# Delta stage: merge products of 64 result rows in pairs, and second mask copy on ScalarE

### What is the reference?

```python
def step(St, inp):
    q_t, k_t, v_t, g_t, b_t = inp
    St = St * jnp.exp(g_t)[..., None, None]
    v_old = jnp.einsum('bhk,bhkv->bhv', k_t, St)
    delta = (v_t - v_old) * b_t[..., None]
    St = St + k_t[..., None] * delta[:, :, None, :]
    o = jnp.einsum('bhk,bhkv->bhv', q_t, St)
    return (St, o)
```

### What does the change do?

`v` and `y` of levels 1 and 2 write the result of even units to PSUM partitions 0 to 63 and that of odd units to 64 to 127, at the same columns; level 0 issues two products of 64 result rows in place of one of 128. `X` and `X64` hold odd units in partitions 64 to 127 (the other half stays zero), so that `V[h]` can hold two units one above the other. The mask of level 1 goes away, its copy becomes a plain one of 128 x 256 on ScalarE, and so does that of level 2 (64 x 512 before). `a_mid` becomes four pieces of 32 x 128, `a_last` two of 64 x 256, `xa` four transposes and `xb` six, each of 32 x 128.

```diff
+        def every(h, side):
+            return slice(h * HU + side, (h + 1) * HU, 2)
+        def rows_of(side, first, n=32):
+            return slice(HALF * side + first, HALF * side + first + n)
+        def sides(h, s):
+            return pI[h][:].rearrange("p u j -> p (u j)")[:, 0:HU // 2 * HALF].rearrange(
+                "p (u m s) -> p u m s", u=HU // 2, s=s)
+        def flat_sides(h):
+            return pI[h][:].rearrange("p u j -> p (u j)")[:, 0:HU // 2 * HALF].rearrange("p (u s) -> p u s", s=HALF)
 # ScalarE
-            def m_last(at, h):
-                act.wait_ge(s_Vp[h], 3 * at.H + 3)
-                act.activation(V[h][0:HALF], pairs(h, HALF)[0:HALF, :, 0], ACT.Copy).then_inc(s_V[h], 1)
             def a_last(at, h):
-                act.activation(Y[at.s][0:HALF, half(h), HALF:], pairs(h, HALF)[0:HALF, :, 0],
-                               ACT.Copy).then_inc(s_merged[h], 1)
+                ps = flat_sides(h)
+                act.activation(Y[at.s][0:HALF, every(h, 0), HALF:], ps[0:HALF], ACT.Copy)
+                act.activation(Y[at.s][0:HALF, every(h, 1), HALF:], ps[HALF:], ACT.Copy).then_inc(s_merged[h], 1)
             def m(at, lh):
-                if lh >= 4:
-                    m_last(at, lh - 4)
+                l, h = divmod(lh, 2)
+                if l:
+                    act.wait_ge(s_Vp[h], 3 * at.H + l + 1)
+                    act.activation(V[h][:, 0:HU // 2], flat_sides(h), ACT.Copy).then_inc(s_V[h], 1)
             def a_mid(at, h):
-                act.activation(Y[at.s][0:32, half(h), 32:64], ps[0:32, :, 0], ACT.Copy)
-                act.activation(Y[at.s][64:96, half(h), 96:], ps[32:64, :, 1], ACT.Copy).then_inc(s_merged[h], 1)
+                for side in range(2):
+                    act.activation(Y[at.s][0:32, every(h, side), 32:64], ps[rows_of(side, 0), :, 0], ACT.Copy)
+                    last = act.activation(Y[at.s][64:96, every(h, side), 96:], ps[rows_of(side, 32), :, 1], ACT.Copy)
+                last.then_inc(s_merged[h], 1)
 # VectorE
             def m(at, lh):
-                if l == 2:
+                if l:
                     return
             def xa(at, h):
-                dve.transpose(X[0:32, half(h), 0:32], Y[at.s][0:32, half(h), 0:32])
-                dve.transpose(X[32:64, half(h), 32:64], Y[at.s][64:96, half(h), 64:96]).then_inc(s_xa[h], 1)
+                for side in range(2):
+                    us = every(h, side)
+                    dve.transpose(X[rows_of(side, 0), us, 0:32], Y[at.s][0:32, us, 0:32])
+                    last = dve.transpose(X[rows_of(side, 32), us, 32:64], Y[at.s][64:96, us, 64:96])
+                last.then_inc(s_xa[h], 1)
...
 # TensorE, v
+                    if l:
+                        mm = pe.matmul(sides(h, s)[rows_of(u % 2, 0, HALF), u // 2], above(g, l), right,
+                                       start=True, stop=True)
+                    else:
+                        for side in range(2):
+                            to = rows_of(side, 0, HALF)
+                            mm = pe.matmul(pairs(h, s)[to, u], nl[:, g, to], right, start=True, stop=True)
 # TensorE, y
+                    if l:
+                        mm = pe.matmul(flat_sides(h)[rows_of(u % 2, 0, HALF), u // 2], (X, X64)[l - 1][:, g],
+                                       V[h][:, u // 2], start=True, stop=True)
+                    else:
+                        for side in range(2):
+                            to = rows_of(side, 0, HALF)
+                            mm = pe.matmul(pairs(h, s)[to, u].rearrange("p m s -> p (m s)"), X16[:, g, to], V[h][:, u],
+                                           start=True, stop=True)
```

More of the change, by code:

```diff
@@ L561, in above @@
         def above(g, l):
-            first = (0, 32, 0)[l]
-            return nl[:, g, first:first + (P if l == 0 else HALF)]
+            first = (None, 32, 0)[l]
+            return nl[:, g, first:first + HALF]
         def flat(t):
@@ L1049, in m @@
                 l, h = divmod(lh, 2)
-                if l == 2:
+                if l:
                     return
                 s = MERGE[l]
[L1053 to L1057, removed]
+                dve.wait_ge(s_Vp[h], 3 * at.H + 1)
+                mask = k.c(C_LEVEL, HALF).rearrange("p (m s) -> p m s", s=s)
+                dve.tensor_tensor(V[h][:].rearrange("p u (m s) -> p u m s", s=s), pairs(h, s), over(mask, 1, HU),
+                                  ALU.mult).then_inc(s_V[h], 1)
             def a(at, lh):
@@ L1070, in xa @@
                 dve.wait_ge(s_merged[h], 3 * at.H + 1)
-                dve.transpose(X[0:32, half(h), 0:32], Y[at.s][0:32, half(h), 0:32])
-                dve.transpose(X[32:64, half(h), 32:64], Y[at.s][64:96, half(h), 64:96]).then_inc(s_xa[h], 1)
+                for side in range(2):
[3 more added lines that the diff above has]
+                last.then_inc(s_xa[h], 1)
             def xb(at, h):
                 dve.wait_ge(s_merged[h], 3 * at.H + 2)
-                dve.transpose(X64[32:64, half(h), 0:32], Y[at.s][0:32, half(h), 0:32])
-                dve.transpose(X64[0:32, half(h), 32:64], Y[at.s][32:64, half(h), 32:64])
-                dve.transpose(X64[0:32, half(h), 0:32], Y[at.s][0:32, half(h), 32:64]).then_inc(s_xb[h], 1)
+                for side in range(2):
+                    us = every(h, side)
+                    dve.transpose(X64[rows_of(side, 32), us, 0:32], Y[at.s][0:32, us, 0:32])
+                    dve.transpose(X64[rows_of(side, 0), us, 32:64], Y[at.s][32:64, us, 32:64])
+                    last = dve.transpose(X64[rows_of(side, 0), us, 0:32], Y[at.s][0:32, us, 32:64])
+                last.then_inc(s_xb[h], 1)
             def rhs_(at, c):
@@ L1196, in v @@
                     pe.wait_ge(s_zero, N_ZERO)
-                rows = slice(0, HALF if l else P)
                 for u in range(HU):
                     g = h * HU + u
-                    mm = pe.matmul(pairs(h, s)[rows, u], above(g, l), odd(Y[at.s][:, g:g + 1], s)[:, 0],
-                                   start=True, stop=True)
+                    right = odd(Y[at.s][:, g:g + 1], s)[:, 0]
+                    if l:
[5 more added lines that the diff above has]
+                            mm = pe.matmul(pairs(h, s)[to, u], nl[:, g, to], right, start=True, stop=True)
                 mm.then_inc(s_Vp[h], 1)
@@ L1215, in y @@
                     pe.wait_ge((s_xa if l == 1 else s_xb)[h], at.H + 1)
-                left, rows = (X16, X, X64)[l], slice(0, HALF if l else P)
                 for u in range(HU):
-                    mm = pe.matmul(pairs(h, s)[rows, u].rearrange("p m s -> p (m s)"), left[:, h * HU + u], V[h][:, u],
-                                   start=True, stop=True)
+                    g = h * HU + u
+                    if l:
+                        mm = pe.matmul(flat_sides(h)[rows_of(u % 2, 0, HALF), u // 2], (X, X64)[l - 1][:, g],
+                                       V[h][:, u // 2], start=True, stop=True)
+                    else:
+                        for side in range(2):
+                            to = rows_of(side, 0, HALF)
+                            mm = pe.matmul(pairs(h, s)[to, u].rearrange("p m s -> p (m s)"), X16[:, g, to], V[h][:, u],
+                                           start=True, stop=True)
                 mm.then_inc(s_Yp[h], 1)
```

2 lines of the change are left out of this document (1 added, 1 removed).

### Where does the old version spend its time?

How to read it: one execution, slowest core, us unless ns; L and a number is a source line. 1 busy time by engine, 2 the same in 40 slices (tenths; PEclk the granted TensorE clock), 3 DMA queues, 4 the chain that set the end, 5 groups by cost and what they waited for, 6 DMA issues and landing times. The chain is left out here.

```text
span 1700.3 us, 28667 instructions
## 1 busy us (share of the span) xinstructions
PE 1587.0 (93%) x9280; PEld 1168.9 (69%) x9280; DVE 1216.5 (72%) x2565; ACT 860.2 (51%) x2367; POOL 908.4 (53%) x1101
## 2 busy tenths in 40 slices
PE   2689999999999999999999999999899899997997
PEld 2368778777787777877778777777655455555675
DVE  5679888898897978989788788894354354434445
ACT  1646757667576675766757667572311123341121
POOL 1647668686676866768668686672400112231332
PEclk8889999999999999999999999999999977778999
DMA  1120220201202012020120201200021360000413
GB/s 51 60 67 10 59 55 20 62 14 55 59 16 62 14 55 61 14 62 14 54 61 14 62 15 53 49 8 12 1 81 38 130 232 1 1 1 10 147 53 109
DMA packets 128642, 82.58 MB, mean 49 GB/s; under 512 B 92304, under 2 KB 110992, under 8 KB 128368
## 3 DMA queue, kind: packets, MB, share of 16 engines
q1 hardware_dynamic: 125152, 73.52, 15.4%
q0 software_dynamic: 2256, 6.18, 1.0%
q10 hardware_dynamic: 1088, 1.05, 0.2%
HBM read 62.97 MB, written 17.74 MB: 47 GB/s over the span
## 5 line engine op out<-in xcount | busy, mean ns | idle before, releaser
L926 DVE SCALAR_TENSOR_TENSOR dr_acc<-dr_raw,dr_wh,dr_acc 128x512 f32<-128x512 f32 x384 | 363.5, 960 | 46.1 <-ACT dr_acc L792 42.1
L1138 PE MATMUL dr_pp<-xnT,dr_wh 128*128 128x512 f32 x512 | 243.5, 609 | 6.0 <-DMA dr_wh<-in_w_head 5.4
L1138 PEld LDWEIGHTS dr_pp<-xnT,dr_wh 128*128 128x128 f32 x512 | 93.1, 194 | 88.6 <-issue 72.1
L1218 PEld LDWEIGHTS dr_pI<-dr_V,dr_X 128*64 128x64 f32 (+1 forms) x1536 | 125.3, 156 | 40.4 <-issue 30.5
L717 POOL TENSOR_TENSOR dr_dT<-dr_rows,dr_hs 128x512 f32<-128x512 f32 x64 | 76.5, 1195 | 134.2 <-issue 119.6
L1200 PEld LDWEIGHTS dr_pI<-dr_Y,dr_nl 128*64 128x64 f32 (+1 forms) x1536 | 125.5, 156 | 17.9 <-issue 13.5
L1170 PE MATMUL dr_pp<-dr_wh,xnT 128*128 128x256 f32 x512 | 124.5, 387 | 12.6 <-DVE x L1118 6.6
L1218 PE MATMUL dr_pI<-dr_V,dr_X 128*64 128x64 f32 (+1 forms) x1536 | 134.5, 242 | 0.2 <-DVE dr_V L1056 0.2
L1200 PE MATMUL dr_pI<-dr_Y,dr_nl 128*64 128x64 f32 (+1 forms) x1536 | 132.4, 240 | 1.7 <-DMA dr_Y<-dr_blocks_y 1.5
L791 ACT ACTIVATE dr_raw<-dr_pp 128x512 f32<-128x512 f32 x128 | 75.9, 593 | 107.2 <-PE dr_pp L1138 68.1
L1290 PE MATMUL dr_pp<-dr_wo,xn 128*128 128x256 f32 x512 | 124.3, 386 | 3.6 <-issue 1.8
(11 more groups left out here) (292 smaller groups left out, 3736.3 us busy)
## 6 DMA issues: line engine op xcount, KB each, us to landing
dr_rows<-gt_rows SPq DMA_DIRECT2D x64, 256.0 KB, 3.5
dr_wh<-in_w_head SPq DMA_DIRECT2D x16, 776.0 KB, 4.6
ex_w<-in_moe SPq DMA_DIRECT2D x18, 608.0 KB, 11.1
dr_wo<-in_w_out SPq DMA_DIRECT2D x16, 256.0 KB, 4.7
dr_sorted_x<-ex_zero SPq DMA_DIRECT2D x1, 3999.0 KB, 29.5
so_xt<-dr_sorted_x SPq DMA_DIRECT2D x3, 1032.0 KB, 9.3
m_w<-in_moe SPq DMA_DIRECT2D x8, 384.0 KB, 3.1
dr_blocks_l<-dr_nl SPq DMA_DIRECT2D x128, 16.0 KB, 1.7
```

What stands on the lines that cost most here:

```text
L926: dve.scalar_tensor_tensor(acc[q][:], raw[q][:, w:w + S], wh[at.ps][:, col:col + 1], acc[q][:], ALU.mult, ALU.add).then_inc(done[q], 1)
L1138: mm = pe.matmul(flat(ps), wh[at.ps][:, w0:w0 + P], k.xnT[:, kt, b * S:(b + 1) * S], start=(kt == 0), stop=(kt == KT - 1))
L1218: mm = pe.matmul(pairs(h, s)[rows, u].rearrange("p m s -> p (m s)"), left[:, h * HU + u], V[h][:, u], start=True, stop=True)
```

### What were the times without the change?

| | |
|---|---|
| median of 3 runs | 1705.91 us (1701.83 to 1708.55) |
| span of the profiled execution, first to last instruction | 1700.3 us |
| its own time outside the span | not listed apart; the span is 1.5 to 8.3 us below the runs |
| TensorE busy | 1587.0 us, 93% of the span |
| VectorE, GpSimd, ScalarE busy | 1216.5, 908.4, 860.2 us |

### What was expected?

TensorE sets the pace, with a second circle through lane work, DMA, gap, ScalarE, nscal, cm3 and nl3 nearly as long. Fifteen turns' 15.8 us plus the last turn's 5.8, say 22, off 1705.9 gives 1684 us; range 1652 to 1712.

### What happened to the run time?

Change in run time: -1.0%.

The changed kernel has a median of 1686.98 us over 7 runs (1681.62 to 1693.35), the kernel before 1705.31 over 7 (1692.54 to 1708.55): a ratio of 0.990 with a 95% interval of 0.9873 to 0.9926, so 1.0% faster. The forecast of 1684 us is 3 us off; the profiled execution took 1681.62 us, its span 1679.8 where 1678 was forecast.

The account below looks back on a forecast made before the run.

Parts of the forecast that it names:

- TensorE's part: v and y product groups: two halves overlap fully, saving 0.49 or 0.65 us a group, 6.5 us a head.
- Prices on the other engines: Estimated times of smaller copies and transposes on ScalarE and VectorE; VectorE net +0.8 us a head.
- Steps 1 and 2: Middle of the turn: y2 waits for m2 until 542.77; a2 ends at 545.67, making v4 0.26 us late.
- with `gap1` at 541.73 held: Assumption for following the turn: GpSimd's gap1 still ends at 541.73 after the change.
- Steps 3 to 6: From v4 to lane12: solve0 0.98 us early, nscal 0.61, nl3 about 1.05, so the turn about 1.05 shorter.
- The sum of the turns: Fifteen turns of the head loop, each 1.05 us shorter, together 15.8 us.
- small pieces at their upper prices: Lower bound of the turn's gain, about 0.3 us, if small ScalarE and VectorE pieces cost their upper estimates.
- The last turn: Final turn, with no next head: TensorE savings count until solve0 and one group later; 5.8 us taken.
- The stages outside: Conv, recall and MoE stages: no line touched, so counted as no change in the sum.
- No overlap: Rival on TensorE's products: halves do not overlap, 1.4 us a head longer, +22 us, 1728; chance 0.12.
- ScalarE decides: Rival: m2 behind dexp1 and dearer pieces make a2 1.1 us or more late; up to about 1715; chance 0.08.
- Passage in full: Rival: TensorE's 6.5 us a turn all arrives, 104 us less, 1602; more than 3 us a turn, chance 0.06.

Follow-up runs that it names:

- One half first: Changed kernel with all products of one column half issued before the other's in each v and y group: 1699.25 us, ratio 0.9976 against the kernel before.
- the copies on ScalarE: Kernel before with only m2 and m3 of level 1 made plain 64 x 512 copies on ScalarE, mask left out: 1721.49 us, ratio 1.0098.
- the copies on VectorE: Changed kernel with the plain level-1 copies m2 and m3 on VectorE instead of ScalarE: 1687.62 us, ratio 0.9924 against the kernel before.

### Why was the prediction right, and where it was off?

- **TensorE's part: right.** Full overlap, 1.08 us for a level-0 group and 0.61 for the others, forecast 1.08 and 0.59. One half first shows what it needs: products that alternate. The rule that I weighed against it (the Trainium skill, TensorE: Matmul & The Clock Gate, section Packing small matmuls: weight loads overlap running products only where the row group differs) would, as I read it, have given no gain; the measurement decides against it for this pair of halves.
- **Prices on the other engines: right within 0.02 us.** The half transpose took 0.30 (estimate 0.32), the 32 x 128 piece 0.25 to 0.27 (0.26), the 128 x 256 copy 0.36 (0.37).
- **Steps 1 and 2: the places right, the times 0.7 us too late.** `m2` behind `dexp1` and `a2` behind both are the waits that stop TensorE (1.67 and 1.32 us). What failed is the premise "with `gap1` at 541.73 held". Its last operation fell from 1.73 to 1.26 us and started 0.22 us earlier, since the work beside it on VectorE had moved: before, a tap was under way when it began, and now it begins ahead of that tap. That is read from the timelines. The premise was also taken from one turn: in the kernel before `gap1` ends at 20.1 in the five turns with `gap0` from 13.97 to 14.25 and at 20.9 to 21.0 in the five from 14.47 to 15.01, and the turn length hides it, since TensorE set that. So `v4` was 0.47 early for 0.26 late.
- **Steps 3 to 6: right from there on.** `solve0` came 1.76 us early (forecast 0.98), `nscal` 1.44 (0.61), and the distance from `nscal` to the next `yl` is 36.4 us before and after, and 36.5 with one half first and with the copies on ScalarE. By itself that proves little, as `nl3` waited for nothing in the kernel before and the distance was the same. After the change `nl3` waits 1.00 us for `cm3` in each of the 15 turns, as forecast, so GpSimd's list from `nscal` on does set the turn; but VectorE's list follows closely: with the copies on VectorE `nscal` was 0.55 us earlier and the turn no shorter.
- **The sum of the turns: right by two errors.** A typical turn gained 1.5 us, not 1.05. But five turns, in which the rows land late (`gap0` 15.15 to 16.10 after `yl`), last 69.63 to 71.93 us and give back 6.8: 15 x 1.5 - 6.8 = 15.7, for 15 x 1.05 = 15.8 forecast. That the two errors cancel so closely is luck. Before, `gap0` at 15.62 left its turn at 70.50: TensorE was busy throughout and nothing waited for it. The change used up that slack, and the landing time of a transfer is now on the path. I had put this into the range only as "small pieces at their upper prices", not as a scatter of the transfer. The forecast also left TensorE's clock out: it names waits of 1.5 to 3 us before `y2`, and behind waits of 2.45 to 3.1 us there the granted clock fell in four of five turns, some 2.4 us of the 6.8.
- **The last turn: right.** 5.3 us for 5.8. The stages outside, which I had put at nothing, came to +3.7 and -3.2 in these two profiles, and that they cancel is luck too.
- **The rivals.** No overlap: fell. ScalarE decides: its mechanism is there (in the kernel before it costs 1.0%), but not its size. Passage in full: 5.7 us a turn less of busy time on TensorE (6.5 forecast) gave 1.0 on average, and level 0's share, 2.6 us, gave 0.2.

### What carries over to other kernels?

Products of 64 result rows at full contraction run nearly two at a time if they alternate between the column halves; in blocks of one half they hardly do. Before counting on the bound engine's saving, follow the turn to the first operation that now waits for another engine, and ask how much the release of that operation scatters: slack that the bound engine had hidden is spent first. An engine that now waits can also lose its clock: read the granted clock turn by turn, as a turn that looks right at 1.00 says nothing of the others. An earlier transfer is no gain by itself, as its consumer may move beside work that slows it or is slowed by it; the turn length against the transfer's arrival, turn by turn, shows the best place.
